# Attention steps with the output projection in the other bank, later norm transposes and earlier additions

## What was changed

TensorE: the projection of batch g-2 is written to bank0 and stands after the transposes of the last probabilities of batch g-1; the norm transposes of batch g+1 stand after the second scores (in the first step of a layer they stay); the wait for the addition to the residual stands before them. In the tail of layer 1 a piece of the shared expert's work comes after the last projection. ScalarE: the eviction of the last probabilities comes before the first exponentials, that of the norm transposes after recip. VectorE: both first maxima and subtractions, then the addition and the second norm's statistics, and the first norm's statistics after the third maximum.

```diff
@@ TensorE, attention_step @@
                 if three:
                     norm2_t(g - 3)
-                if two:
-                    project_out(g - 2, bank[1])
                 if some:
                     prob_transposes(g - 1, 3)
+                if three:
+                    pe.wait_ge(stage_ready, staged(layer, g - 3))
+                if two:
+                    project_out(g - 2, bank[0])
                 if start:
                     pe.wait_ge(wv_in, 16)
                     values(0, 0, bank[1])
-                if three:
-                    pe.wait_ge(stage_ready, staged(layer, g - 3))
-                if not final_step:
+                if n == 0:
                     norm_t(g + 1)
...
-                if two:
-                    pe.wait_ge(x_new, g - 1)
                 if some:
                     weighted_values(g - 1, 1 - par, 0, batches)
...
+                if two and not final_step:
+                    pe.wait_ge(x_new, g - 1)
+                if some and not final_step:
+                    norm_t(g + 1)
                 prob_transposes(g, 0)
                 if some and not final_step:
                     queries(g + 1)
@@ TensorE, tail of layer 1 @@
                     weighted_values(g, 1, 1, placed(1, B - 1))
-                    shared_gate_up(0, 2)
                     project_out(g, bank[1])
                     pe.wait_ge(logit_done, B - 2)
                     norm2_t(g - 1)
+                    shared_gate_up(0, 2)
                     route_logits(g - 1, bank[0])
@@ ScalarE, attention_step @@
                 if some:
+                    probs_t(g - 1, 3)
                     exps(g, 0)
-                    probs_t(g - 1, 3)
...
-                if not final_step:
+                if n == 0:
                     norm_t(g + 1)
...
                 if some:
                     recip(g - 1, 0)
+                if some and not final_step:
+                    norm_t(g + 1)
@@ VectorE, attention_step @@
                 if not (layer == 1 and n == 0):
                     max_sub(g, 0, start)
+                    max_sub(g, 1, start)
                 if start:
-                    max_sub(g, 1, start)
                     scale_rows()
-                if ahead:
-                    norm_stats(layer, b + 2, False)
                 if two:
-                    add_attention(layer, b - 2, g - 2, bank[1])
-                if not start and not (layer == 1 and n == 0):
-                    max_sub(g, 1, start)
-                if two:
+                    add_attention(layer, b - 2, g - 2, bank[0])
                     norm2_stats(b - 2, g - 2, layer == 0 and n == 2)
...
                 max_sub(g, 2, start)
+                if ahead:
+                    norm_stats(layer, b + 2, False)
                 if some:
                     normalise_out(g - 1, 0)
```

## The computation

```python
def attention(xq, ctx, Wq, Wk, Wv, Wo, bo):           # twice, once per layer
    q, k, v = heads(xq @ Wq.T), heads(ctx @ Wk.T), heads(ctx @ Wv.T)
    probs = softmax(einsum('bhqd,bhkd->bhqk', q, k) / 4)
    return merge(einsum('bhqk,bhkd->bhqd', probs, v)) @ Wo.T + bo

x = x + tanh(g_xattn[0]) * attention(layernorm(x), ctx, ...)
x = x + tanh(g_ffn[0]) * experts_by_position(layernorm(x))     # 8 experts, d_ff 704
x = x + tanh(g_xattn[1]) * attention(layernorm(x), ctx, ...)   # with biases on q, k, v
x = x + tanh(g_ffn[1]) * (routed_top2(h) + shared(h))          # h = layernorm of layernorm(x), 7 routed experts, d_ff 1024
```

## Where the time went without the edit

| | us |
|---|---|
| median of 3 runs | 869.77 (866.08 to 872.19) |
| the profiled execution's own time | 871.15 |
| its span in the profile | 869.4 |
| PE busy | 827.6 (95%) |
| DVE busy | 536.9 (62%) |
| ACT busy | 444.2 (51%) |
| POOL busy | 276.3 (32%) |

### One profiled run, no edit

One profiled execution on the slowest core, in us unless ns is written; L12 is line 12 of the kernel. 1 busy time (PEld: TensorE's weight loads), 2 busy tenths in 40 slices (PEclk: granted clock), 3 DMA queues, 4 the chain that ended last, 5 costly groups with the idle time before them and its releaser, 6 DMA issues.

```text
span 869.4 us, 16981 instructions
## 1 busy us (share of the span) xinstructions
PE 827.6 (95%) x5604; PEld 725.1 (83%) x5604; DVE 536.9 (62%) x1171; ACT 444.2 (51%) x1033; POOL 276.3 (32%) x329
## 2 busy tenths in 40 slices
PE   8799989999978999879999999999999999999997
PEld 6567757999956777668888999989999999989986
DVE  4578854556585888366446574636557473645658
ACT  3567756777665777432323452616345361625331
POOL 5234424887763452145561002020100102020130
PEclk9999999999998999989999999999999999999999
DMA  6333273876520000301113422314233231413252
GB/s 206 90 93 129 71 283 120 254 234 216 169 66 9 7 6 6 99 0 37 56 51 93 131 72 78 115 41 121 72 97 92 64 107 54 132 38 101 63 192 100
DMA packets 72647, 86.17 MB, mean 99 GB/s; under 512 B 29226, under 2 KB 45292, under 8 KB 72470
## 3 DMA queue, kind: packets, MB, share of 16 engines
q1 hardware_dynamic: 65382, 69.55, 27.0%
q10 hardware_dynamic: 3664, 9.46, 2.9%
q0 software_dynamic: 3552, 6.55, 2.3%
HBM read 63.28 MB, written 23.58 MB: 100 GB/s over the span
## 4 chain that ended last, share of the span: by engine, by line
PE 79%; DVE 8%; ACT 4%; issue 3%; SPq 2%; ACTq 1%; DMA 1%; POOL 0%; DVEq 0%; POOLq 0%
PE score L298 13%; PE score L299 13%; PE score L300 13%; PE bank_p L304 11%; PE bank_p L305 6%; PE bank L641 2%; PE bank_p L610 2%; DVE mx L1484 2%; PE bank L623 2%; PE bank L619 2%; PE score L599 1%; PE bank L633 1%; SPq L388 1%; PE bank L620 1%; PE bank L626 1%
## 5 line engine op out<-in xcount | busy, mean ns | idle before, releaser
L1272 ACT ACTIVATE silu<-score 128x366 f32<-128x366 f32 (+1 forms) x144 | 72.5, 504 | 265.5 <-PE score L300 265.5
L304 PE MATMUL bank_p<-w_both,hid_hi 128*122 128x512 f32 (+1 forms) x432 | 152.6, 396 | 0.5 <-DVE hid_lo L1675 0.5
L1667 DVE TENSOR_TENSOR prod<-silu,score 128x366 f32<-128x366 f32 (+1 forms) x144 | 81.9, 569 | 113.3 <-ACT silu L1272 112.9
L298 PE MATMUL score<-xe_hi,w_both 128*128 128x366 f32 x448 | 147.5, 329 | 0.0
L299 PE MATMUL score<-xe_lo,w_both 128*128 128x366 f32 x448 | 147.4, 329 | 0.0
L300 PE MATMUL score<-xe_hi,w_both 128*128 128x366 f32 x448 | 147.2, 329 | 0.0
L2187 POOL DMA_INDIRECT slots_out<-yh,home_of x42 | 40.8, 972 | 331.4 <-DVE yh L1824 329.3
L305 PE MATMUL bank_p<-w_both,hid_lo 128*122 128x256 f32 (+1 forms) x432 | 121.0, 280 | 0.0
L304 PEld LDWEIGHTS bank_p<-w_both,hid_hi 128*122 128x122 f32 (+1 forms) x432 | 79.5, 184 | 21.4 <-DVE hid_lo L1675 1.6
L2003 POOL TENSOR_TENSOR w_both<-raw,w_both 128x512 fp32r<-128x512 f32 x62 | 82.6, 1360 | 34.0 <-ACT w_both L1054 27.2
L298 PE MATMUL score<-act_hi,w_both 128*128 (+2 forms) x256 | 87.9, 343 | 3.7 <-DVE prod L1667 3.7
(11 more groups left out here) (250 smaller groups left out, 1659.2 us busy)
## 6 DMA issues: line engine op xcount, KB each, us to landing
raw<-w_second_d SPq DMA_DIRECT2D x108, 256.0 KB, 2.7
raw<-w_first_d SPq DMA_DIRECT2D x56, 256.0 KB, 3.4
yh<-slot_rows SPq DMA_DIRECT2D x7, 674.6 KB
slot_rows<-yh ACTq DMA_DIRECT2D x5, 771.0 KB, 3.4
slots_out<-yh ACTq DMA_DIRECT2D x5, 512.0 KB, 4.3
slot_rows<-yh SPq DMA_DIRECT2D x3, 771.0 KB, 5.8
v_rest<-values SPq DMA_DIRECT2D x128, 1.6 KB
raw<-w_first_d ACTq DMA_DIRECT2D x8, 256.0 KB, 3.3
```

What stands on the lines that cost most here:

```text
L298: nc.tensor.matmul(o, a_hi, b_hi, start=start, stop=False)
L304: nc.tensor.matmul(o, a_hi, b.rearrange("p c d -> p (c d)"), start=start, stop=False)
L1272: nc.scalar.activation(silu[0:rows_n, buf, 0:width], src, ACT.Silu).then_inc(silu_done, 1)
L1667: nc.vector.tensor_tensor(prod[0:rows_n, buf, 0:width], silu[0:rows_n, buf, 0:width], up, ALU.mult).then_inc(gu_free, 1)
```

## Expected

The prediction took TensorE as nearly the bound in the steady attention steps; its terms, -5.2 + 4.4 + 1.8 - 1.0 = 0.0 us, gave 869.5 us, with 865.0 to 874.5 us as the range.

## Measured

Slower: a run takes 0.55% more time than it did.

The changed kernel takes 873.76 us (870.88 to 877.01, 16 runs) where the kernel before, run beside it, takes 869.28 us (863.23 to 873.35, 16 runs): ratio 1.0055, 95% interval 1.0035 to 1.0075. It is slower, by a little over half a per cent.

What follows compares the result with a forecast made beforehand.

Steps and rivals of the forecast that it cites:

- a sum of gains and losses that cancel: Whole kernel: -5.2 (addition wait) + 4.4 (probability evictions) + 1.8 (norm-transpose evictions) - 1.0 (tail) = 0.0 us.
- about as long as TensorE's added work: Layer 1: the moved statistics delay the normalisation by about TensorE's added work; no term in the sum.
- The wait for the addition goes: Attention steps 2 to 5 of each layer: TensorE's wait for the residual addition disappears, 8 x 0.65 = 5.2 us gained.
- ScalarE's evictions give it back: Attention steps: probability evictions cost 0.3 us in ten and 0.7 us in two, 4.4 us; norm-transpose evictions 1.8 us.
- the 0.68 us saved: Layer 0 steps: 13.12 us against 12.44 us without VectorE's statistics; the difference is TensorE waiting for the projection's addition.
- its term: Next batch's norm-transpose eviction before its queries: about 0.60 us against five transposes of 0.7 us, 0.15 us in twelve steps, 1.8 us.
- The tail gains 1 us: Tail: the last projection comes earlier, worth perhaps 1 us.
- The rival named: ScalarE's evictions become the chain, 0.7 us more in each of 14 steps, 879.5 us; slower by over 1% had chance 0.04.

## Afterwards

### Why the prediction was wrong

The prediction was no change, 869.5 us, from a sum of gains and losses that cancel. The changed kernel takes 873.76 us against 869.28 us, ratio 1.0055 (1.0035 to 1.0075): slower, clear of the noise.

**The main cause** is VectorE's statistics of the next norm, moved from ahead of the addition to behind the third maximum. In layer 1's steady steps VectorE was busy for 12.1 of 14.1 us, and what follows the third scores there is its chain to the second norm, for which TensorE's transposes wait. The move made that norm late: TensorE stands 0.86 us for it and 0.35 us for its eviction, and the step goes from 14.13 to 15.10 us. With the statistics alone put back in the changed kernel the steps are 14.03 us, and the kernel's ratio to the one before falls from 1.0055 to 1.0021, 2.9 us; a second pair of kernels, with the tail as before in both, gave 872.37 and 869.52 us, 2.85 us. That is about three fifths of the 4.8 us that the ratio stands for. The same move made alone on the kernel before cost 7.1 us (876.36 us against 869.26 us), so the rest of the change takes back part of what it costs.

**The step that failed** is the sentence that the statistics delay layer 1's normalisation "about as long as TensorE's added work", which put a price of zero on it. I had set the delay of VectorE's work, some 1.1 us, against the work that TensorE gained by the norm transposes behind the second scores, and looked only at the normalisation that comes next. The work that comes last in VectorE's list, the second norm, carries the same delay and has its reader at TensorE 1.5 us after the start of the next first scores. Its start was late by 0.94 us, and TensorE's next first scores by 0.84 us (6.42 us behind the second scores, 5.58 us before): so far the two nearly cancel, as the sentence says. What it leaves out is that the second norm's passes took 3.02 us where they had taken 1.81 us. Together the norm ended 0.94 + 1.21 = 2.15 us later behind the second scores, and TensorE waited 0.86 us for it. The passes got longer where the statistics' later place put them beside GpSimd's work (the reciprocal roots of the moved statistics, which GpSimd has ready at 297.19 us, then three elementwise instructions that stand behind them in its list, until 299.81 us). By these times the late start alone would have made no wait: the norm, which ended at 300.09 us, would have been ready at 300.09 - 1.21 = 298.88 us, and TensorE, whose transposes started at 300.14 us, came for it at 300.14 - 0.86 = 299.28 us. This split is an estimate from the traces, and no run tested it: that GpSimd's work is what lengthens the passes is seen side by side, not shown. What the runs show is the cost of both together.

**The wait for the addition goes: right.** TensorE's wait for VectorE's addition to the residual is not in the trace of the changed kernel. Its price of 0.65 us a step was about right as well: before, the layer 0 step without it had been 12.44 us against 13.12 us, and the waits themselves 0.5 to 0.6 us.

**ScalarE's evictions give it back: right, with terms of other sizes.** For each step the sum had 0.3 us of waiting for the eviction of the probabilities, and 0.23 us was measured; it had 0.15 us for that of the next batch's norm transposes, and 0.38 us was measured. Their sum of 0.61 us nearly equals the 0.68 us saved, and layer 0's steps are 13.04 us. It was tested on the changed kernel with the statistics and the tail put back: with 384 of the 512 columns of the next norm's eviction left out, 0.278 us in place of 0.599 us, the steps fell by 0.33 us in both layers and the kernel by 4.0 us, so this eviction is on the path there, and its term was 12 x 0.33 = 4.0 us where the sum had 1.8 us. The Trainium skill's page "ScalarE: Activation LUTs", section "What ACT_TABLE_LOAD costs", gives an ACTIVATE with immediate scale and bias 186 ns and 0.833 ns for each column; an estimate by that figure makes 384 columns less worth 0.320 us, and the trace agrees, 0.599 - 0.278 = 0.321 us.

**What had no wait to save pays all the same.** The sum took the gain in eight steps and the evictions in twelve. Counted from 0, the steps from batch 5 to 6 and from 6 to 7 have no wait for the addition. They had been 12.44 and 12.46 us in layer 0 and are 13.04 and 12.93 us now; in layer 1, with the statistics put back, 13.43 and 13.45 us became 14.02 and 13.93 us. That is 0.60 + 0.47 + 0.59 + 0.48 = 2.1 us more, against small gains in the steps ahead of them. With statistics and tail put back the ratio is 1.0017 (0.9997 to 1.0037), 1.5 us; the sum without its tail term gives 1.0 us, close by some luck, since a term in it was 2.2 us short. That these steps make this rest was read from the traces, not tested apart, and the interval includes no difference. A wait that the sum hasn't: early in layer 0 the changed kernel's TensorE stands for the transfers of v_rest (a part of the values) three times, 3.5 us in all, the last 1.28 us before 74.48 us; the kernel before stands there once, 1.6 us. What the steps ahead of that gain is partly lost in it.

**The tail gains 1 us: wrong.** The sum had 1 us for the last projection coming earlier in layer 1's tail. With the shared expert's work put back ahead of it, and nothing else, the ratio was 1.0054 against 1.0055. The earlier projection found the output not yet normalised, and the transposes behind it the second norm not ready: one wait of 3.7 us became one of 4.4 and one of 1.4 us, and the time shows nothing of the difference.

**The rival named**, ScalarE's evictions at 0.7 us in every step and 879.5 us, overstated them: they are 0.23 and 0.38 us. The side it pointed to was right, for another engine in the main.

### What to carry to other kernels

Work moved within one engine's list delays all that stands behind it, to the end of the list and round the loop: go through each reader on the other engines, and price the delay where that reader arrives, above all in the layer or stage in which that engine is fullest. Look also at what the other engines will then do beside it, since the delayed passes need not keep their length: here they took 3.02 us next to GpSimd's work and 1.81 us mostly without it. A wait taken off the path is worth only what the next one leaves; before moving filler from between a producer and its eviction, write down the eviction's whole time, as this one counted at 0.33 us of step for 0.32 us of copy. And a step that didn't have the wait pays for the cure with no gain. The Trainium skill's page "Perfetto Trace Analysis", section "Optimization Strategies", says to work on the engines that TensorE waits for; the runs agree, with the addition that which engine this is differed by stage here, VectorE in layer 1 and ScalarE in layer 0.

### What the runs showed of the hardware

VectorE's pair of passes over 128 x 256 fp32 from the residual (SCALAR_TENSOR_TENSOR) took 0.87 us where GpSimd did nothing beside it (kernel before, 284.23 us), 1.43 us with GpSimd at work beside it for all of that time (statistics put back, 296.69 us) and 1.89 us in three steps of the changed kernel; in layer 0 four passes of TENSOR_SCALAR took 1.50 us before and 2.51 us after. GpSimd's own two instructions beside them went from 1.27 and 0.84 us to 1.50 and 1.21 us, though its spans are rough. An eviction of 128 x 512 fp32 from PSUM took 0.599 us on ScalarE and one of 128 x 128 took 0.278 us. From the end of TensorE's transposes, as the trace models it, to the start of their eviction there were 0.03 to 0.17 us, and from an eviction's end to TensorE's next start 0.05 to 0.13 us. TensorE's granted clock was 1.00 (2.4 GHz) from 293.5 to 336 us in the kernels before and after, so it isn't the clock that sets layer 1's steps apart. The runs of one kernel still spread over 5 to 10 us, more than the whole effect, and there the clock differs with them: of 34 runs of the kernel before, the six fastest (864.01 to 865.67 us) had a mean granted clock of 0.989 to 0.993 and the six slowest (870.01 to 872.60 us) one of 0.980 to 0.986. Between kernels it doesn't: with only the tail put back the median clock was 0.987 at 872.37 us, in the kernel before 0.986 at 867.89 us.
